# A two-layer graph attention block on eight cores: score columns by VectorE reductions, and rows of f2 spread through DRAM

### What does this kernel compute?

```python
# layer norm + ReLU, then a graph layer on 256 nodes with 256 features
h = maximum(layernorm(x), 0)
mi, mj = h @ Wi.T, h @ Wj.T
x = x + deg[None, :, None] * (mi + b) + einsum('ij,bjo->bio', adj, mj)
# layer norm + ReLU, then attention with 4 heads, then one attention of width 256 on all heads
h = maximum(layernorm(x), 0)
def gat_heads(x, adj, W, a):
    Wh = einsum('bnf,hfo->bhno', x, W)
    f1 = einsum('bhno,ho->bhn', Wh, a[:, :O])
    f2 = einsum('bhno,ho->bhn', Wh, a[:, O:])
    e = leaky(f1[..., :, None] + f2[..., None, :], 0.01)
    e = where(adj > 0, e, -1e9)
    return einsum('bhnm,bhmo->bhno', softmax(e), Wh)
h = elu(gat_heads(h, adj, W_heads, a_heads)).transpose(0, 2, 1, 3).reshape(B, N, -1)
out = elu(gat_heads(h, adj, W_out[None], a_out[None])[:, 0])
y = maximum(out @ w1 + b1, 0) @ w2 + b2 + out
x = x + layernorm(y) * ln_gamma + ln_beta
```

### What does the change do?

The columns `W_heads @ a` are made on VectorE: TensorE spreads each vector of `a_heads` over the partitions (`spread_a`, transposes of a broadcast column), and `head_columns` multiplies it with the weights and sums along the free axis. The turning of the weights, their product with `a_z` and the turning back go away, with ScalarE's copies between them. For batches 1 to 3, the four columns of f2 are stored to DRAM by SP's queue and loaded back broadcast to all partitions in `rows_kept` (SBUF, 4 KB on each partition, in the place of the raw weights `wij`); `masked` reads them from there. Batch 0 and the second layer still use `rows_of`. All engines' orders, the order of the heads and the banks are set anew; seven pairs of matmuls on zeros (`warm_up(2, ...)`) are put into TensorE's opening. On SP's queue the load of `a_heads` moves ahead of the layer-0 weights. The scalings `own_scaled` of batches 0 and 1 move to ScalarE, `x_plus_bias(1)` and `wv_low(0)` to GpSimd, `x_plus_bias(3)` and `wo_low(0)` to VectorE.

The diff, cut to its core:

```diff
-        a_z = sb("a_z", [P, H, DT, NF])
+        wv_columns = sb("wv_columns", [P, DT, NF])
         wo_columns = sb("wo_columns", [P, KT, 2])
-        head_rows_kept = sb("head_rows_kept", [NF, D])
...
+        rows_dram = nc.dram_tensor("rows_dram", (BATCHES, NT * P, H), F32, kind="Internal").ap()
...
+        rows_kept = wij[:, :, :, :].rearrange("p s f d -> p (s f d)").rearrange("p (n h) -> p n h", h=H)
...
+            def rows_store(b):
+                sp.wait_ge(f12_ready, b + 1)
+                with nc.allow_non_contiguous_dma("one row of four sums for each node"):
+                    sp.dma_start(rows_dram[b].rearrange("(t p) h -> p t h", p=P), f12[:, b, :, H:NF]).then_inc(rows_out, 16)
+
+            def rows_load(b):
+
+                sp.wait_ge(rows_out, 16 * (b - ROWS_BY_DMA[0] + 1))
+                if b > ROWS_BY_DMA[0]:
+                    for k in range(2):
+                        sp.wait_ge(z_ready[k], b)
+                else:
+                    sp.wait_ge(wij_lo, 2)
+                sp.dma_start(rows_kept.rearrange("p n h -> p (n h)"),
+                             rows_dram[b].rearrange("n h -> (n h)").partition_broadcast(P)).then_inc(rows_in, 16)
+
             load_first()
             load_adjacency()
+            load_a_heads()
             load_wij(0)
             load_wij(1)
             load_first_bias()
             load(1)
             load(2)
             load(3)
-            load_a_heads()
             load_head(0)
             load_head(1)
             load_head(2)
             load_head(3)
             load_layer2()
             load_ffn()
+            rows_store(1)
+            rows_load(1)
+            rows_store(2)
+            rows_load(2)
+            rows_store(3)
+            rows_load(3)
...
-            def turn_w(h):
+            def spread_a(h):
 
                 pe.wait_ge(constants, CONST_IDENT)
-                pe.wait_ge(*head_landed(h))
-                for f in range(DT):
+                pe.wait_ge(a_heads_in, 16)
+                for s in range(2):
                     for o in range(DT):
-                        c = NF + h * D + o * P
-                        last = nc.tensor.transpose(tiles(BANK_WT[h])[:, o, f * P:(f + 1) * P], wv[:, f, c:c + P], ident[:, :])
-                last.then_inc(wt_psum, 1)
-
-            def head_rows(h):
-
-                pe.wait_ge(constants, CONST_A)
-                pe.wait_ge(wt_and_rows_kept, h + 1)
-                for o in range(DT):
-                    last = nc.tensor.matmul(head_row, a_z[:, h, o, :], wv_t[:, h * DT + o, :],
-                                            start=(h == 0 and o == 0), stop=(h == H - 1 and o == DT - 1))
-                last.then_inc(columns_psum, 1)
-
-            def turn_columns():
-
-                pe.wait_ge(wt_and_rows_kept, H + 1)
-                for f in range(DT):
-                    last = nc.tensor.transpose(head_column[:, f, :], head_rows_kept[:, f * P:(f + 1) * P], ident[0:NF, 0:NF])
-                last.then_inc(columns_psum, 1)
+                        last = nc.tensor.transpose(tiles(BANK_SPREAD[h])[:, s, o * P:(o + 1) * P],
+                                                   a_h[:, h, o, s:s + 1].to_broadcast([P, P]), ident[:, :])
+                last.then_inc(spread_psum, 1)
 
...
             warm_up(18, 0)
             turn_adjacency()
+            spread_a(0)
+            spread_a(1)
             gathered(0)
             pe.wait_ge(degrees, 2)
             turn_h1(0)
             spread_bias()
+            spread_a(2)
             own_products(0)
+            spread_a(3)
             neighbour_products(0)
+            gathered(1)
             pe.wait_ge(deg_b_ready, 2)
-            turn_w(0)
-            turn_w(1)
             turn_h1(1)
-            gathered(1)
-            turn_w(2)
-            turn_w(3)
+            pe.wait_ge(columns1_ready, 2)
+            warm_up(2, 2)
             own_products(1)
-            pe.wait_ge(wt_and_rows_kept, 3)
-            head_rows(0)
-            head_rows(1)
-            head_rows(2)
-            head_rows(3)
-            turn_h1(2)
             neighbour_products(1)
             pe.wait_ge(x1_ready, 1)
+            warm_up(2, 6)
+            warm_up(2, 6)
+            warm_up(2, 6)
+            warm_up(2, 6)
+            turn_h1(2)
+            pe.wait_ge(columns1_ready, 4)
+            warm_up(2, 7)
+            warm_up(2, 7)
             turn_h2(0)
-            turn_columns()
             gathered(2)
             features(0, 0)
...
-            def keep_wt(h):
-                act.wait_ge(wt_psum, h + 1)
-                nc.scalar.activation(wv_t[:, h * DT:(h + 1) * DT, :], tiles(BANK_WT[h]), ACT.Copy).then_inc(wt_and_rows_kept, 1)
-
-            def keep_head_rows():
-                act.wait_ge(columns_psum, H)
-                nc.scalar.activation(head_rows_kept[:, :], head_row, ACT.Copy).then_inc(wt_and_rows_kept, 1)
-
...
+            def head_columns(h):
+
+                dve.wait_ge(spread_psum, h + 1)
+                dve.wait_ge(*head_landed(h))
+                dve.wait_ge(columns1_ready, h - 1 if h > 1 else 0)
+                for n, (f, s) in enumerate((f, s) for f in range(DT) for s in range(2)):
+                    last = nc.vector.tensor_tensor_reduce(junk[:, 4 * (h % 2) + n, :], wv[:, f, NF + h * D:NF + (h + 1) * D],
+                                                          tiles(BANK_SPREAD[h])[:, s, :], 1.0, 0.0, ALU.mult, ALU.add,
+                                                          wv_columns[:, f, s * H + h:s * H + h + 1])
+                last.then_inc(columns1_ready, 1)
+
             def head_columns_high():
-                dve.wait_ge(columns_psum, H + 1)
-                nc.vector.tensor_copy(wv_s[0][:, :, 0:NF], head_column).then_inc(columns1_ready, 1)
+                dve.wait_ge(columns1_ready, COLUMNS1)
+                nc.vector.tensor_copy(wv_s[0][:, :, 0:NF], wv_columns[:, :, :]).then_inc(columns1_ready, 1)
 
             def head_columns_low():
-                keep_low(wv_s[1][:, :, 0:NF], head_column, wv_s[0][:, :, 0:NF], columns1_ready, COLUMNS1_HI, columns1_ready)
+                keep_low(wv_s[1][:, :, 0:NF], wv_columns[:, :, :], wv_s[0][:, :, 0:NF], columns1_ready, COLUMNS1_HI, columns1_ready)
 
...
                 if u == 0:
                     for j in range(WV_CHUNKS):
                         dve.wait_ge(wv_lo[j], 1)
-                dve.wait_ge(rows_psum[k], b + 1)
+                by_dma = k < 2 and b in ROWS_BY_DMA
+                if by_dma:
+                    dve.wait_ge(rows_in, 16 * (b - ROWS_BY_DMA[0] + 1))
+                else:
+                    dve.wait_ge(rows_psum[k], b + 1)
                 for h, mx, col in ((LAST, m24, 0),) if k == 2 else ((2 * k, m2, 2 * k), (2 * k + 1, m2, 2 * k + 1)):
                     dve.wait_ge(p_ready[h], b)
                     for i in ts:
                         last = nc.vector.tensor_tensor_reduce(
-                            z[h][:, i, :], tiles(BANK_ROWS[k][b])[:, h % 2, :], mask[:, i, :], 1.0, -3e38, ALU.add, ALU.max,
+                            z[h][:, i, :], rows_kept[:, :, h] if by_dma else tiles(BANK_ROWS[k][b])[:, h % 2, :], mask[:, i, :], 1.0, -3e38, ALU.add, ALU.max,
                             mx[:, b, i, col:col + 1])
...
             h1_low(0)
-            own_scaled(0)
             statistics_1(1)
+            aht_low(0)
+            setup_mask()
+            shift_1(1)
             h1t_low(0)
-            aht_low(0)
-            shift_1(1)
             statistics_1(2)
-            own_scaled(1)
-            setup_mask()
+            head_columns(0)
+            head_columns(1)
+            statistics_1(3)
             first_residual(0)
+            head_columns(2)
+            h1t_low(1)
+            aht_low(1)
             statistics_2(0)
             shift_1(2)
-            h1t_low(1)
-            x_plus_bias(1)
-            wv_low(0)
-            statistics_1(3)
+            head_columns(3)
+            first_residual(1)
+            head_columns_high()
             shift_2(0)
             wv_low(1)
-            aht_low(1)
+            statistics_2(1)
+            head_columns_low()
+            shift_1(3)
             layer2_columns(0)
+            h2t_low(0)
             layer2_columns(1)
...
             ffn_residual(3)
+            hidden_low(4)
             statistics_3(3)
-            times_gamma(3)
             ffn_residual(4)
             statistics_3(4)
+            times_gamma(3)
+            times_gamma(4)
             output(3)
-            times_gamma(4)
             output(4)
```

More of the change, by code:

```diff
@@ L122, in gnn_block_kernel @@
         BANK_AD = 0
[L123 to L139, removed]
+        BANK_BIAS = 4
+        BANK_SPREAD = [1, 2, 5, 7]
+        BANK_H1T = [0, 4, 6, 4]
+        BANK_AH = [3, 3, 0, 2]
+        BANK_X1 = [6, 2, 5, 3]
+        BANK_H2T = [7, 0, 2, 1]
+        BANK_L2 = [4, 6, 2, 2]
+        BANK_OT = [2, 7, 0, 2, 3]
+        BANK_FF = [1, 1, 6, 6, 7]
+        BANK_Y = [3, 6, 0, 4, 5]
```

(352 more changed lines are left out.)

290 lines of the change are left out of this document (106 added, 184 removed).

### Where does the old version spend its time?

The page is one execution under the profiler, slowest core; times in us unless marked ns, Lnnn a source line. Parts: engine busy times, 40 slices in busy tenths (PEclk is TensorE's granted clock), DMA queues, the critical chain, the costliest instruction groups (busy, mean ns, idle before and its releaser), DMA issues.

```text
span 147.4 us, 3396 instructions; the slowest of 8 cores (147.2 to 147.9 us)
## 1 busy us (share of the span) xinstructions
PE 138.5 (94%) x1054; PEld 129.1 (88%) x1054; DVE 126.9 (86%) x394; ACT 114.6 (78%) x273; POOL 54.0 (37%) x60
## 2 busy tenths in 40 slices
PE   6989999999999999999999999999999999979950
PEld 2378967999999999999999999999999999958830
DVE  1488997999879999979999889779985999898993
ACT  4296997698999998978998989899965995175520
POOL 2139834076195200462000760229319030500532
PEclk9999999999999999999999999999999999999998
DMA  4899992000000000000000000000020000020022
GB/s 95 221 313 281 232 193 62 2 0 4 0 0 0 7 0 0 2 7 0 0 0 2 4 0 0 4 2 0 0 71 7 0 0 4 0 71 0 0 73 73
DMA packets 6708, 6.39 MB, mean 43 GB/s; under 512 B 801, under 2 KB 6562, under 8 KB 6690
## 3 DMA queue, kind: packets, MB, share of 16 engines
q1 hardware_dynamic: 6690, 6.17, 15.7%
HBM read 5.12 MB, written 1.05 MB: 42 GB/s over the span
## 4 chain that ended last, share of the span: by engine, by line
PE 85%; DVE 4%; issue 3%; ACT 3%; DMA 2%; POOL 1%; POOLq 1%; SPq 0%; ACTq 0%; DVEq 0%
PE bank L464 53%; PE bank L612 16%; PE bank L474 9%; PE bank L574 3%; PE bank L508 2%; DMA x_all<-in_x_dram 2%; PE bank L500 1%; DVE x_all L1544 1%; DVE st L1285 1%; POOLq L34 1%; POOL rs L295 1%; POOL rs L342 0%; ACT h_f L893 0%; ACT h_hi L907 0%; DVE ot_lo L1246 0%
## 5 line engine op out<-in xcount | busy, mean ns | idle before, releaser
L961 ACT ACTIVATE p_all<-z_all,negm 128x256 f32<-128x256 f32 x40 | 19.9, 503 | 1.2 <-DVE negm L1403 1.2
L950 ACT ACTIVATE z_all<-z_all,f 128x256 f32<-128x256 f32 x40 | 17.9, 502 | 1.8 <-DVE m L1393 1.8
L384 POOL TENSOR_TENSOR p_all<-p_all,rinv 128x512 f32<-128x512 f32 x7 | 8.0, 1146 | 28.2 <-DVE rinv L1419 28.2
L1393 DVE CUSTOM_DVE_ANT_0 z_all<-bank,mask 128x256 f32<-128x256 f32 x40 | 14.6, 420 | 1.7 <-issue 0.8
L1246 DVE TENSOR_TENSOR pt_lo<-bank,pt_hi 128x512 fp32r<-128x512 f32 (+1 forms) x19 | 12.3, 659 | 1.9 <-ACT pt_hi L975 1.8
L391 POOL TENSOR_TENSOR ob<-hh_all,b_r 128x512 f32<-128x512 f32 (+1 forms) x5 | 5.3, 1065 | 23.4 <-DVE hh_all L1456 14.3
L342 POOL TENSOR_TENSOR rs<-ve,neg_half 128x2 f32<-128x2 f32 x8 | 7.4, 928 | 17.4 <-DVE ve L1292 17.2
L612 PE MATMUL bank<-wo_hi,ht_hi 128*128 128x258 f32 x64 | 13.6, 293 | 0.0
L464 PE MATMUL bank<-pt_hi,wh_hi 128*128 128x256 f32 x64 | 13.4, 289 | 0.0
L612 PE MATMUL bank<-wo_lo,ht_hi 128*128 128x258 f32 x64 | 12.9, 283 | 0.0
L993 ACT ACTIVATE p_all<-bank,minus_one 128x512 f32<-128x512 f32 x16 | 10.9, 680 | 2.4 <-PE bank L464 2.4
(11 more groups left out here) (164 smaller groups left out, 431.5 us busy)
## 6 DMA issues: line engine op xcount, KB each, us to landing
z_all<-in_L_gnn_W_heads_dram SPq DMA_DIRECT2D x4, 256.0 KB, 7.5
hh_all<-in_L_gnn_W_out_dram SPq DMA_DIRECT2D x1, 1024.0 KB, 10.2
x_all<-in_x_dram SPq DMA_DIRECT2D x3, 256.0 KB, 5.7
out_dram<-x_all SPq DMA_DIRECT2D x3, 256.0 KB, 2.2
wij<-in_L_gnn_W_t_dram SPq DMA_DIRECT2D x2, 256.0 KB, 5.1
y_yg<-in_L_gnn_w_dram SPq DMA_DIRECT2D x2, 256.0 KB, 7.5
x_all<-in_x_dram SPq DMA_DIRECT2D x2, 128.0 KB, 2.8
p_all<-in_adj_t_dram SPq DMA_DIRECT2D x1, 256.0 KB, 4.5
```

The costliest lines, as they stand in the source:

```text
L384: nc.gpsimd.tensor_tensor(p[h], p[h], rinv[h][:, b].broadcast_to([P, NT, N]), ALU.mult).then_inc(pn_ready[h], 1)
L950: nc.scalar.activation(z[h][:, i, :], z[h][:, i, :], ACT.Prelu, bias=f1, alpha=SLOPE).then_inc(leaky_ready[h], 1)
L961: last = nc.scalar.activation(p[h][:, i, :], z[h][:, i, :], ACT.Exp, bias=m, accum_out=rsum[h][:, b, i, :])
L1393: last = nc.vector.tensor_tensor_reduce(z[h][:, i, :], tiles(BANK_ROWS[k][b])[:, h % 2, :], mask[:, i, :], 1.0, -3e38, ALU.add, ALU.max, m ...
```

### What were the times without the change?

| what | value |
|---|---|
| time, median of 3 runs | 151.16 us (149.79 to 151.38) |
| profiled execution, its own time | 150.69 us |
| spans of the eight cores | 147.2 to 147.9 us |
| granted clock of TensorE | 0.986 to 0.996 of full |
| TensorE (PE) busy | 138.5 us, 94% |
| TensorE's weight load (PEld) busy | 129.1 us, 88% |
| VectorE (DVE) busy | 126.9 us, 86% |
| ScalarE (ACT) busy | 114.6 us, 78% |
| GpSimd (POOL) busy | 54.0 us, 37% |
| chain that ended last, by engine | PE 85%, DVE 4%, issue 3%, ACT 3%, DMA 2% |

### What was predicted before the run?

The prediction took TensorE to bound the kernel from 13 to 128 us, with VectorE nearly as full. It summed +2.0 - 2.6 - 0.4 = -1.0 us from 151.2 us and predicted 149.9 us, range 147.6 to 152.4 us.

### What happened to the run time?

Change in run time: +11.5%.

The changed kernel took 168.88 us (median of 4 runs, 167.06 to 170.29) beside 150.83 us for the kernel before: a ratio of 1.1151, 95% interval 1.1103 to 1.1199, 18 us slower. The spans of the eight cores now differ, 159.6 to 166.9 us, and the granted clock of TensorE is 0.939 to 0.970 where it was 0.986 to 0.996.

What follows compares the result with a forecast made beforehand.

Steps and rivals of the forecast that it cites:

- The step that failed: Between f2 and the masks, the rows' round trip through DRAM would mostly hide under 6 to 10 us of other VectorE work.
- The strongest way to a slower kernel: VectorE starves TensorE between 30 and 50 us, one round trip late: 153.0 us; slower by over 1% had chance 0.24.
- The opening: Before the first features: TensorE lighter by about 3.6 us, but VectorE sets the pace, so 2.0 us lost.
- the shift of batch 0's second norm: In VectorE's opening, behind the new column reductions: to come at about 26.9 us instead of 21.06 us.
- the first features: End of the opening: to start near 29.9 us instead of 27.88 us, 2.0 us lost.
- The sixteen reductions for the score columns: In VectorE's opening: new work starting 0.35 us apart, 5.6 us in all.
- The 0.4 us in the tail: In the tail, one multiply leaves the path of the last statistics, a gain of about 0.4 us.
- the 24 transposes: On TensorE after the opening: six of ten groups of rows of f2 go away, a gain of 2.6 us.
- Too much work on VectorE: Part of the slower case: VectorE full in the opening and behind with the second layer's columns, 2.8 us more left over.

### Why was the prediction wrong?

The prediction gave 149.9 us, 1 us faster, and the kernel took 168.88 us beside 150.83 us, 18 us slower.

**The main cause: the round trip of the rows through DRAM outlasts the work that was put in front of it, in each of three batches.** From the copy of the sums f2 to the first mask that reads them it takes 9.2, 8.3 and 9.6 us in the batches 1 to 3. The new order gives VectorE 6.2 to 6.6 us of other work in between, so it stood idle for 2.9, 1.7 and 3.4 us, 8.0 us in all. With the rows loaded once and early (other values in place of f2), and nothing else changed, the kernel took 155.68 us: 13.2 of the 18 us are this wait and what followed from it. With the store left out and the load still issued behind the copy, it took the same, 155.77 us: the load alone, 5.3 us to landing there, is covered, and the store's 2.9, 1.7 and 3.6 us ahead of it are what breaks through. Put into the kernel before, whose orders have less work ahead of the masks, the same DMA and strided masks cost 27 us (178.05 us).

**The step that failed.** The prediction gave the round trip no term in its sum. It said that the trip "must hide under some 6 to 10 us of other VectorE work; I expect that it mostly does". The work was at the low end, 6.2 to 6.6 us, and the trip took 8.3 to 9.6 us. It was never sized as a sum of two transfers, of which the kernel issues the second only when the first has landed. The page of before had rows to bound it (KB each, median us from issue to landing):

```profile
z_all<-in_L_gnn_W_heads_dram SPq DMA_DIRECT2D x4, 256.0 KB, 7.5
...
out_dram<-x_all SPq DMA_DIRECT2D x3, 256.0 KB, 2.2
...
p_all<-in_adj_t_dram SPq DMA_DIRECT2D x1, 256.0 KB, 4.5
```

A store of 256 KB to DRAM took 2.2 us, and loads of 256 KB to SBUF took 4.5 to 7.5 us while other transfers ran. Two such legs give an estimate of 6.7 to 9.7 us, above the low end of the cover. The store of only 4 KB in the kernel after took 1.7, 2.9 and 3.6 us. The Trainium skill, page DMA: Bandwidth & Descriptors, section Anatomy of one DMA, gives a fixed cost of about 2.0 us to each DMA issued by GpSimd's path, most of it the confirmation of the write, heaviest for HBM; these stores, on SP's queue, took from a little less than that to nearly twice as much.

**The rival was named, and priced too low.** The strongest way to a slower kernel that the prediction gave, a starved TensorE and "a round trip comes late once", at 153.0 us, was the right kind and the wrong size. It came late three times, and 8.0 us of idle VectorE cost 13.2 us. Between the changed kernel and the one with the early load, 14.5 us of span divide into 8.2 us of idle TensorE and 6.3 us in which TensorE did the same list of work more slowly, 144.0 us busy and not 137.7 us. The granted clock was 0.72 from 50 to 60 us and 0.66 from 80 to 90 us, so partly at 1.2 and not at 2.4 GHz, with and just behind TensorE's idle stretches; with the early load it was 1.00 in both. The prediction had no term for the clock.

**A term was missing: the stride.** The masks now read every fourth value, 16 bytes apart. One takes 603 ns and not 420 ns, which the sum left out. With the rows packed, on top of the early load, the mask fell to 417 ns and the kernel from 155.68 to 150.15 us: 5.5 us, and 6.0 us by the two ratios. The Trainium skill, page Advanced Engine Details and Errata, section Memory Cachelines, says that SBUF has lines of 16 bytes and that an access to a new line each time pays a penalty; the trace agrees, 417 ns packed and 614 ns with one value from each line.

**What held, and what is open.** With neither round trip nor stride (rows loaded early and packed), the changed kernel takes 150.15 us, 1.0% (0.6 to 1.3%) less than before, where the prediction had 1.0 us less. That the totals agree does not confirm the terms, and is in part luck. The opening was taken too dearly: the shift of batch 0's second norm was to come at 26.9 us and came at 25.05 us, and the first features were to start 2.0 us later and start 0.96 us later. The sixteen reductions for the score columns follow each other at 0.34 us, as forecast. By the copy of f1 and f2 of batch 1 the changed kernel was 0.9 us ahead, and no run says which of its many reorderings gave that. The 0.4 us in the tail was not tested. Whether the 24 transposes are worth their 2.6 us is open too: the kernel before without them, with packed rows in SBUF, took 154.15 us, with its masks slowed beside GpSimd by 6.3 us in all.

**Rivals that fell.** Too much work on VectorE as the main cause: its busy time, 135.8 us, stays at 135.3 us in the run that wins back 13.2 us; what the stride adds to its work costs the 5.5 us above. The new orders: with those of before, the DMA costs more, 27 us.

### What carries over to other kernels?

A value that goes through DRAM pays for two transfers in a row; measure the work between its making and its first use in the engine's order, and compare it with the sum of both legs, in each batch. Here the load alone fitted and cost nothing (155.77 us beside 155.68 us), while 8.0 us of excess cost 13.2 us, as TensorE not only stood idle but also ran at a lower granted clock. And an operand that moves from PSUM to SBUF is another operand: look at its stride, and at what GpSimd does meanwhile.

### What did the runs show of the hardware?

- VectorE's operation with two tensors from SBUF is held up while GpSimd runs a large one of its own on SBUF: 1.59 us beside a GpSimd subtraction of 2.22 us, 0.41 us without, and never over 0.43 us with one tensor in PSUM, though in the kernel before most of these masks ran beside GpSimd. The Trainium skill, page GPSIMD Engine Reference, section Specifications, says that GpSimd shares its SBUF interfaces with VectorE and that instructions with two SBUF inputs contend; this is what the trace shows. Beside GpSimd's operations on 128x2 values the packed masks took 0.41 to 0.43 us. In the orders of the change no mask from SBUF ran beside a large one of GpSimd's for more than 0.1 us (589 to 657 ns with the stride, 414 to 420 ns packed). Of the 24 packed masks in the orders of before, seven started while a large GpSimd operation ran and took 0.91 to 1.59 us; each of them ended about 0.3 us behind the end of that operation. One that had started 0.16 us ahead of it was not held up (0.42 us).
- A broadcast load of 4 KB to every partition, 512 KB in all, took 5.1 to 6.1 us to landing (medians of three kernels), and a store of 4 KB in rows of 16 bytes 1.7 to 3.6 us in the kernel after and 2.6 to 4.5 us in the kernel before with the same DMA.
- TensorE's granted clock fell after some of its idle stretches and not after others. In the kernel after it was 0.72 from 50 to 60 us, with a wait of 4.2 us there, and 0.66 from 80 to 90 us, with waits of 1.9 and 1.5 us. With the rows loaded early the longest wait between 40 and 120 us was 1.5 us and the clock stayed at 1.00. With the store left out the same wait of 1.5 us stood at 75 us, and from 70 to 80 us two of the eight cores had 0.85 and 0.83, the other six 1.00.
